# Two alternating banks for all projections, earlier normalisation, transfers on another queue, and thresholds kept as float bits, in a fused attention and expert kernel

### What is the reference?

```python
xn = _layernorm(x)
# attention in windows of 64 rows, 16 heads of 32
qkv = xn.reshape(B, nW, 64, D) @ qkv_w + qkv_b
attn = softmax(einsum('bnqhd,bnkhd->bnhqk', q, k) * scale + rel_pos_bias)
a = einsum('bnhqk,bnkhd->bnqhd', attn, v).reshape(B, S, D) @ proj_w + proj_b
# experts: each takes its top 1024 rows
scores = (xn @ Wg.T).T                                # [8, 8192]
top_vals, token_idx = top_k(scores, 1024)
token_w = softmax(top_vals)
xg = xn[token_idx]
h = silu(einsum('eic,ehc->eih', xg, W1)) * einsum('eic,ehc->eih', xg, W3)
y = einsum('eih,ech->eic', h, W2) * token_w[..., None]
out = x + a + zeros.at[token_idx].add(y)
```

### Which lines change?

The value projections (V_BANK) and the output projection's tiles (P_BANK) no longer use the banks of the scores, but alternate between the two banks of queries and keys (QB, KB); the waits for copies out of the banks follow. The loads of the residual rows, the stores of the normalised rows and the loads of rows ahead are issued by SyncE between the small transfers of the probabilities, and no longer by ScalarE; ScalarE loads the rows of the chunk after the next at the end of a chunk. Statistics and normalisation of the next rows move into the first segment of the chunk, the turning of their blocks to the end of the second. The search keeps its key and thresholds as the bits of the float, so that only the first round converts them.

The functions that moved to SyncE are shown only where they now stand; the first chunk's order, which changes in the same way, is left out.

```diff
         SP, OT, OT2, QB, KB = 0, 4, 5, 6, 7
-        V_BANK, P_BANK, FINAL_BANK = (0, KB, 0, KB), (0, 1, QB, KB), (0, 1, 2, 3)
+        V_BANK, P_BANK, FINAL_BANK = (QB, KB, QB, KB), (QB, KB, QB, KB), (0, 1, 2, 3)
         X_BANK = ((QB, OT, OT2, KB), (0, 1, 2, 3))
...
+            def load_res(c):
+                if c == 0:
+                    sp.wait_ge(raw_lo, ALL_SPLIT)
+                else:
+                    sp.wait_ge(out_stored, 16 * c)
+                sp.dma_start(x_res[:, :, :], d["x"][c]).then_inc(res_loaded, 16)
+            def load_x_ahead(j):
+                if j > FAR:
+                    sp.wait_ge(turned_f, KC * (j - FAR))
+                sp.dma_start(x_f[:, :, :], d["x"][j]).then_inc(xf_loaded, 16)
+            def keep_xn_ahead(j):
+                sp.wait_ge(xnf_ready, TT * (j - FAR + 1))
+                sp.dma_start(d["xn"][j], xt_f[:, :, :]).then_inc(xnf_stored, 16)
+            def keep_xn(c):
+                sp.wait_ge(xn_ready, TT * (c + 1))
+                sp.dma_start(d["xn"][c], xt_plain[c % 2][:, :, :]).then_inc(xn_stored, 16)
             def load_back(c):
...
                 spread_probs(s - 2)
+                load_res(c - 1)
                 if c == HUNT:
...
                 if FAR < j <= NCH:
-                    load_back_ahead(j - 1)
+                    keep_xn_ahead(j - 1)
+                if n < FAR:
+                    keep_xn(n)
                 spread_probs(s - 1)
...
                     load_back(n)
+                if FAR < j <= NCH:
+                    load_back_ahead(j - 1)
                 spread_probs(s)
+                if j == FAR:
+                    sp.wait_ge(xn0_stored, 2 * 16 * TT * NQ)
+                if FAR <= j < NCH:
+                    load_x_ahead(j)
                 if c == NCH - 1:
...
+            load_res(NCH - 1)
             sp.wait_ge(lists.xg_in, 16 * TT)
...
                 subtract_max(s - 1)
-                normalise(s - 1)
                 if n < FAR:
                     layernorm_rstd(n)
+                normalise(s - 1)
                 subtract_max(s)
...
             def store_out(c):
...
                 act.dma_start(d["out"][c], x_res[:, :, :]).then_inc(out_stored, 16)
...
                 o_hi_part(s - 3, 1)
-                if FAR < c + LEAD <= NCH:
-                    keep_xn_ahead(c + LEAD - 1)
                 own_blocks(s - 2)
-                load_res(c - 1)
                 q_part(s, 0)
...
             def chunk(c):
-                s, n, j = G * c, c + 1, c + LEAD
+                s = G * c
                 last = c == NCH - 1
                 o_hi_part(s - 3, 1)
-                if FAR < j <= NCH:
-                    keep_xn_ahead(j - 1)
-                if n < FAR:
-                    load_x(n)
                 own_blocks(s - 2)
-                load_res(c - 1)
                 if last:
...
                 k_part(s + 1, 1)
-                if n < FAR:
-                    keep_xn(n)
                 own_blocks(s)
                 o_hi_part(s - 1, 3)
-                if j == FAR:
-                    act.wait_ge(xn0_stored, 2 * 16 * TT * NQ)
-                if FAR <= j < NCH:
-                    load_x_ahead(j)
...
                 k_part(s + 3, 3)
+                if c + 2 < FAR:
+                    load_x(c + 2)
...
             k_part(3, 3)
+            load_x(2)
             for c in range(1, HUNT):
...
             o_hi_part(s + 1, 1)
-            load_res(NCH - 1)
             probs_t_part(s + 2)
...
                 pe.wait_ge(turned, KC * (c - 1))
+                pe.wait_ge(s_ready, G * (c - 1) + 2)
                 for k in range(KC):
...
                 pe.wait_ge(turned_f, KC * (j - FAR + 1))
+                pe.wait_ge(s_ready, G * (j + 1 - LEAD) + 2)
                 for k in range(KC):
...
             def project_v(c, t):
-                if t % 2:
-                    pe.wait_ge(k_ready, G * c + t // 2 + 1)
-                elif G * c + t // 2 >= 1:
-                    pe.wait_ge(s_ready, G * c + t // 2)
+                pe.wait_ge(k_ready if t % 2 else q_ready, G * c + t // 2 + 1)
                 for k in range(KC):
...
                     pe.wait_ge(o_ready, s)
-                    pe.wait_ge(s_ready, s + 2)
-                elif t == 2:
                     pe.wait_ge(q_ready, s + 3)
-                elif t == 3:
+                elif t == 1:
                     pe.wait_ge(k_ready, s + 3)
+                else:
+                    pe.wait_ge(out_ready, TT * c + t - 1)
                 for k in range(KC):
...
                 pv(s - 2, 2)
-                pe.wait_ge(v_ready, TT * c + 1)
                 slot_read(c, 1)
...
+                pe.wait_ge(v_ready, TT * c + 1)
                 project_q(s + 1, 1)
...
                 lists_of(3)
-                pe.wait_ge(v_ready, TT * c + 3)
                 slot_read(c, 3)
...
+                pe.wait_ge(v_ready, TT * c + 3)
                 project_q(s + 2, 2)
...
                 project_out(c - 1, 1)
-                if ahead:
-                    gate_ahead(j - 1)
                 lists_of(5)
...
                 lists_of(6)
+                if ahead:
+                    gate_ahead(j - 1)
                 pv(s, 0)
                 lists_of(7)
-                pe.wait_ge(out_ready, TT * (c - 1) + 2)
                 if n < FAR:
...
                 dve.wait_ge(count_mm, i + 1)
...
                 then(v.tensor_copy(kept_i[:, :], kept[:, :]))
-                then(v.scalar_tensor_tensor(key[:, :], kept_i[:, :], 30 - 2 * i, key[:, :], ALU.logical_shift_left, ALU.bitwise_or))
+                then(v.scalar_tensor_tensor(key[:, :], kept_i[:, :], 30 - 2 * i, key[:, :], ALU.logical_shift_left, ALU.bitwise_xor))
+                if i == 0:
+                    then(v.tensor_scalar(flip[:, 0:1], key[:, :], 31, 0x7FFFFFFF, ALU.arith_shift_right, ALU.bitwise_and))
+                    then(v.scalar_tensor_tensor(key[:, :], key[:, :], -1, flip[:, 0:1], ALU.bitwise_xor, ALU.bitwise_xor))
...
-                then(v.scalar_tensor_tensor(cand[:, :], pattern[:, :], 30 - 2 * i, key[:, 0:1].to_broadcast([P, 3]),
-                                            ALU.logical_shift_left, ALU.bitwise_or))
-                threshold_float()
+                then(v.scalar_tensor_tensor((thr if i else cand)[:, :], pattern[:, :], 30 - 2 * i, key[:, 0:1].to_broadcast([P, 3]),
+                                            ALU.logical_shift_left, ALU.bitwise_xor))
+                if i == 0:
+                    threshold_float()
                 for j in range(2):
...
-                then(v.tensor_copy(cand[:, :], key[:, 0:1].to_broadcast([P, 3])))
-                threshold_float()
-                bound = thr[:, 0:1].bitcast(F32)
+                bound = key[:, 0:1].bitcast(F32)
                 v.tensor_scalar(above, gate_s, bound, 0.0, ALU.is_gt, ALU.add, accum_out=cnt[:, 0:1]).then_inc(gt_eq_ready, 1)
...
                 add_bias(s + 1, 1)
-                turn_blocks(c + 1, *range(KC))
+                turn_blocks(c + 1, 0, 1)
                 take(c, 4)
...
                     choose_ties()
+                turn_blocks(c + 1, 2, 3)
                 normaliser(s + 1)
...
                 o_lo_part(s - 3, 1)
+                if n < FAR:
+                    layernorm_stats(n)
                 normaliser(s - 1)
...
                 turn_probs(s - 1)
+                if n < FAR:
+                    layernorm_apply(n)
                 v_part(c, 1)
-                if n < FAR:
-                    layernorm_stats(n)
...
                 o_lo_part(s - 2, 2)
-                if n < FAR:
-                    layernorm_apply(n)
                 normaliser(s)
-                if FAR < j <= NCH:
-                    turn_blocks_ahead(j - 1, 0, 1)
                 v_part(c, 2)
...
                 v_part(c, 3)
-                if FAR < j <= NCH:
-                    turn_blocks_ahead(j - 1, 2, 3)
+                turn_blocks(n, *range(KC))
...
                 o_lo_part(s - 1, 3)
-                turn_blocks(n, *range(KC))
+                if FAR < j <= NCH:
+                    turn_blocks_ahead(j - 1, *range(KC))
                 normaliser(s + 1)
                 finish_rows(c - 1, 0)
-                turn_probs(s + 1)
                 if n < FAR:
                     gate_rows(n)
+                turn_probs(s + 1)
                 finish_rows(c - 1, 1)
+                finish_rows(c - 1, 2)
                 if FAR < j <= NCH:
...
                     layernorm_stats_ahead(j)
-                finish_rows(c - 1, 2)
```

More of the change, by code:

```diff
@@ L571, in load_x @@
                 act.dma_start(rows[c % 2][:, :, :], d["x"][c]).then_inc(x_loaded, 16)
-            def keep_xn(c):
-                act.wait_ge(xn_ready, TT * (c + 1))
-                act.dma_start(d["xn"][c], xt_plain[c % 2][:, :, :]).then_inc(xn_stored, 16)
             def store_out(c):
@@ L581, in store_out @@
                 act.dma_start(d["out"][c], x_res[:, :, :]).then_inc(out_stored, 16)
```

(4 more changed lines are left out.)

### Where does the old version spend its time?

How to read it: one execution, slowest core, us unless ns; L and a number is a source line. 1 busy time by engine, 2 the same in 40 slices (tenths; PEclk the granted TensorE clock), 3 DMA queues, 4 the chain that set the end, 5 groups by cost and what they waited for, 6 DMA issues and landing times.

```text
span 2064.3 us, 39324 instructions
## 1 busy us (share of the span) xinstructions
PE 1961.5 (95%) x16627; PEld 1575.6 (76%) x16627; DVE 1185.0 (57%) x1688; ACT 648.7 (31%) x953; POOL 600.9 (29%) x410
## 2 busy tenths in 40 slices
PE   7899989899998899988899999999999999999997
PEld 5677767677777777776688888888888888888886
DVE  6666668677768898776744544345344543444221
ACT  3333333232333343332333242233332333323221
POOL 1444445444344443454122021211212112102111
PEclk9999999999999999999999999999999999999999
DMA  6333355566542222323444253233532434325311
GB/s 188 111 113 111 105 168 140 140 180 168 146 131 67 58 63 78 84 68 103 154 108 107 81 133 92 55 110 88 128 83 62 126 82 104 91 70 142 61 21 21
DMA packets 170612, 213.63 MB, mean 103 GB/s; under 512 B 31712, under 2 KB 103776, under 8 KB 170464
## 3 DMA queue, kind: packets, MB, share of 16 engines
q1 hardware_dynamic: 124976, 116.12, 20.4%
q0 software_dynamic: 14336, 33.56, 9.1%
q10 hardware_dynamic: 31152, 61.87, 8.7%
HBM read 127.08 MB, written 51.38 MB: 86 GB/s over the span
## 4 chain that ended last, share of the span: by engine, by line
PE 49%; DVE 1%; SPq 1%; ACT 0%; DMA 0%; issue 0%; POOL 0%; POOLq 0%
PE ps_e L59 16%; PE ps_e L60 16%; PE ps_e L61 16%; SPq L197 1%; PE ps_e L157 0%; DMA raw<-in_w 0%; ACT w_hi L1737 0%; DVE w_lo L1848 0%; DVE x_f L145 0%; DVE xn L1854 0%; POOL out_rows L1701 0%; DVE hm L1880 0%; DVE xgt_lo L1859 0%; DVE hot_v L136 0%; ACT x_res L1769 0%
## 5 line engine op out<-in xcount | busy, mean ns | idle before, releaser
L59 PE MATMUL ps_e<-xgt_hi,w_hi 128*128 128x512 f32 x1024 | 404.3, 395 | 7.7 <-DVE xgt_lo L1859 7.7
L61 PE MATMUL ps_e<-xgt_hi,w_lo 128*128 128x512 f32 x1024 | 399.0, 390 | 0.0
L60 PE MATMUL ps_e<-xgt_lo,w_hi 128*128 128x512 f32 x1024 | 399.0, 390 | 0.0
L1880 DVE TENSOR_TENSOR hm<-ps_e,silu 128x512 f32<-128x512 f32 x128 | 88.5, 691 | 457.2 <-PE ps_e L61 456.4
L59 PEld LDWEIGHTS ps_e<-xgt_hi,w_hi 128*128 128x128 f32 x1024 | 192.5, 188 | 46.5 <-DVE xgt_lo L1859 8.4
L1701 POOL DMA_INDIRECT out_rows<-x_res,idx x64 | 100.6, 1572 | 428.1 <-ACT x_res L1769 413.7
L61 PEld LDWEIGHTS ps_e<-xgt_hi,w_lo 128*128 128x128 f32 x1024 | 192.6, 188 | 40.5
L60 PEld LDWEIGHTS ps_e<-xgt_lo,w_hi 128*128 128x128 f32 x1024 | 192.9, 188 | 38.1
L186 POOL DMA_INDIRECT x_in<-xn_rows,idx x64 | 80.1, 1252 | 481.3 <-DVE idx L178 307.5
L59 PE MATMUL ps<-xt_hi,wqk_hi 128*128 128x512 f32 x512 | 209.2, 409 | 4.1 <-DVE v_sb L1268 1.8
L60 PE MATMUL ps<-xt_lo,wqk_hi 128*128 128x512 f32 x512 | 203.4, 397 | 3.9 <-issue 3.9
(11 more groups left out here) (188 smaller groups left out, 3471.6 us busy)
## 6 DMA issues: line engine op xcount, KB each, us to landing
x_f<-in_w SPq DMA_DIRECT2D x48, 512.0 KB
raw<-in_w SPq DMA_DIRECT2D x48, 512.0 KB
x_res<-in_x ACTq DMA_DIRECT2D x16, 1024.0 KB, 8.7
xn<-x_in SPq DMA_DIRECT2D x256, 64.0 KB, 2.0
pt<-pn_sb SPq DMA_DIRECT2D x248, 64.0 KB
out_rows<-x_res ACTq DMA_DIRECT2D x15, 1024.0 KB
xn_rows<-xt_plain ACTq DMA_DIRECT2D x9, 1024.0 KB, 4.2
x_in<-xn_rows SPq DMA_DIRECT2D x28, 256.0 KB, 4.2
```

The source lines that it names most:

```text
L59: nc.tensor.matmul(out, w_hi, x_hi, start=start, stop=False)
L60: nc.tensor.matmul(out, w_hi, x_lo, start=False, stop=False)
L61: return nc.tensor.matmul(out, w_lo, x_hi, start=False, stop=stop)
L1880: v.tensor_tensor(hm[:, m % 2, :], ps[:, 2 * (m % 2) + 1, :], silu[:, m % 2, :], ALU.mult).then_inc(hm_ready, 1)
```

### How long did it take before?

| | us |
|---|---|
| median of 3 runs | 2065.02 |
| lowest, highest run | 2062.08, 2067.38 |
| the profiled execution's own time | 2066.15 |
| its span | 2064.3 |
| TensorE busy | 1961.5 (95%) |
| VectorE busy | 1185.0 (57%) |
| ScalarE busy | 648.7 (31%) |
| GpSimd busy | 600.9 (29%) |
| mean granted TensorE clock | 0.977 |

### What was predicted before the run?

Up to 1030 us TensorE, busy about nine tenths of the time, was taken as the bound, so only its idle time and clock could change. 2065 - 14 - 8 - 6 + 5 = 2042 us, range 2020 to 2066.

### Did it help?

The kernel now needs 2.7% less time.

The changed kernel takes 2009.66 us (median of 4 runs, 2007.58 to 2010.93) against 2065.41 us before (median of 4): ratio 0.9731, 95% interval 0.9714 to 0.9748, about 55.8 us less. The profiled execution spans 2008.9 us, against 2064.3 us, and its mean granted clock rose from 0.977 to 0.990.

What follows compares the result with a forecast made beforehand.

Steps and rivals of the forecast that it cites:

- The gate's wait: TensorE's 13.7 us wait for the turned rows (L832) counted as gone, since the next rows are stored and fetched back earlier.
- The clock: TensorE behind waits at the gate: clock 0.51 for 3.78 us loses 1.9 us; four such waits give about 8 us.
- The key copy's wait: TensorE before the value projection: half of 13.3 us saved, some 6 us, as normalising now stands where the statistics stood.
- The search: Search chunks: dropping two small steps, up to 1.75 us each time, counted as nothing because what follows is stretched instead.
- The banks: Output projection's third tile: wait of up to 4.4 us moves ahead of it, 1 us worse in five chunks, +5 us.
- The forecast's strongest way to a slower kernel: Shared transfer queue and TensorE waiting on VectorE twice a chunk: 45 us cost, giving 2082 us; chance of slower 0.16.

### Why the forecast missed: right causes in chunks 1 to 9, two sizes wrong, one sign wrong

The change took the kernel from 2065.4 to 2009.7 us; 2042 us was forecast, with 2020 to 2066 us as the range. The main cause is the earlier normalisation of the next rows together with the earlier load of these rows: these two moves alone, put into the kernel before, gave 2030.2 us against 2067.8 us beside it, 37.6 us, and undoing the normalisation's move in the changed kernel cost 34.4 us (2044.0 us). The second cause is the two conversion steps that the search no longer makes after its first round: put back, they cost 14.4 us (2024.1 us).

The forecast added up four terms: 14 us saved at the gate, 8 us of clock, 6 us at the key copy, and 5 us lost in the search chunks. The first held. The clock and the key copy were counted at about half of what was measured (17.7 and 11.7 us), and the search, in which the dropped steps had been put at nothing, gained 9.45 us.

- The gate's wait. The forecast took TensorE's 13.7 us wait for the turned rows as gone, because the rows would be stored and fetched back a segment earlier. It is gone from the trace; VectorE's turn, which waited 5.86 us for the rows in the chunk that was read, starts at once. This step was right.
- The clock. The forecast counted 8 us: four half-clock stretches of 1.9 us loss, all behind the gate. This size was wrong. The trace before has eight such stretches in chunks 1 to 9 (29.5 us in all, so about 14.7 us lost) and four more in the search chunks. Only three of the eight follow the gate's wait; three follow a key copy's wait of under 2 us: the granted clock was 0.53 for 3.60 us shortly after one of 1.86 us. TensorE's busy time in chunks 1 to 9 fell by 17.7 us at an equal count of matmuls, and in the search chunks by 4.6 us. The step that failed was to tie the half clock to the gate's wait alone instead of counting the stretches. The Trainium skill, in "TensorE: Matmul & The Clock Gate" under "HAM oscillation — how this bites in real kernels", tells of a kernel whose waits throttle TensorE again in every round of its loop, so that the time lost is more than the waits themselves. The trace agrees in part: each of the eight stretches here comes behind an idle time of 1.86 to 4.78 us, but not in every chunk, and three key copy waits of 1.79 to 1.88 us had full speed behind them.
- The key copy's wait. The forecast counted 6 of 13.3 us, since the normalisation, 3.1 us long, would stand where the statistics had stood. In chunks 1 to 9 11.7 us went (13.3 to 1.6 us). In its new place the normalisation took 1.88 us in the chunk that was read, and the statistics moved into time in which VectorE had waited. With only the normalisation moved, and the transfers left on their queue, the wait was 1.5 us already, so moving the transfers was not needed for it. The forecast's term was half of what was measured.
- The search. The forecast gave +5 us: nothing for the two dropped steps, because the step behind them would be stretched in their place, and 1 us more of waiting in each of five chunks for the new banks. These chunks became 9.45 us shorter, so the sum had the wrong sign, and the step that failed is the nothing for the dropped steps. Half of its reasoning held: the conversion step was mostly stretched (1.75 us for 128x3 elements), and with the steps gone the comparisons behind them grew from 20.0 to 27.4 us. But the two steps were 18.8 us, so against the kernel with the steps put back VectorE was busy for 12.8 us less, and the search chunks were 12.0 us shorter. The Trainium skill, in "SBUF — State Buffer" under "SBUF: two separate sides", says that GpSimd and some VectorE instructions, among them those with two inputs in SBUF, share a port pair as an exclusive lock, held for a whole instruction. The trace agrees as far as it goes: the stretched step ended at 703.11 us, and GpSimd's normalising, begun at 701.18 us, at 703.09 us. Of the 18.8 us, 7.4 us were handed on to the comparisons, and the rest was saved.
- The banks. The forecast said that the wait for VectorE's output rows would move to the third output tile and cost about 1 us more in each search chunk. It did move (9.7 us, now before a projection), with 5.5 us of waits for the key copy beside it. With the old banks the search chunks were 8.1 us shorter and the kernel took 2004.3 us. This part had the right sign; that the whole kernel is faster with the old banks is likely rather than shown, since the intervals of the two ratios overlap (0.9675 to 0.9755, and 0.9714 to 0.9748).
- The forecast's strongest way to a slower kernel was that large transfers hold up the probabilities' small ones on one queue, and that the two banks make TensorE wait on VectorE in every chunk. The first did not show: in chunks 1 to 9 GpSimd's normalising waited 52.8 us for these small transfers before, and not at all after. With the normalisation moved alone, and every transfer on its old queue, 6.5 us of this wait were left. So this is not where the gain lay either: with the residual rows' load back on ScalarE the changed kernel took 2011.7 us, and with two of the transfers moved alone the kernel before took 2056.2 us against 2063.7 us. The second showed in the search chunks only, as told above.

Left open: the whole change gained 55.8 us and the two moves alone 37.6 us, so some 18 us lie between; the conversions are 14 of them and the banks work the other way by about 5, so some 9 us belong to the other moved transfers and to the later turn of the rows ahead. The residual rows' load measured 2.0 us of these, and no run told the rest apart. The parts that were taken back one at a time sum to 45.5 us (34.4 + 14.4 + 2.0 - 5.3) against 55.8 us; the earlier load and the transfers of the rows ahead were not taken back alone, and of the 34.4 us a part is a wait (13.2 us) at a place where only the new banks have one. Whether the difference lies in those parts or in parts that help each other is not shown.

### What carries over to other kernels?

Moving a piece of work earlier paid here in full only when its input was moved earlier too: the normalisation alone gained 18 us, with its load 37.6 us. Count the half-clock stretches of the trace one by one, whatever wait stands before each, because a short wait can cost about as much behind it as in it: 3.6 us at half clock behind a wait of 1.86 us lose about 1.8 us. A step that another engine stretches can still be worth removing: add up what the dropped steps take, and expect only a part to be handed on, here 7.4 of 18.8 us.

### What was not expected of the hardware?

Idle times of TensorE of about the same length had different ends: in the kernel before, after key copy waits of 1.88 us (91.2 us), 1.79 us (146.8 us) and 1.88 us (259.7 us) the matmuls behind ran at full speed, and after 1.86 us (321.7 us) and 1.89 us (445.0 us) the clock stood at half (0.53 and 0.51) for 3.6 and 3.2 us. In the chunk that was read, the four-tile normalisation on VectorE took 1.88 us after the change, with GpSimd idle beside it, and 3.12 us before, with GpSimd busy for part of it; single tiles of it reached 1.75 us against a median of 0.54 us before, and at most 0.55 us after.
